# The linear block's first spread of queries moved from VectorE to GpSimd, with a new order of turns

**Profiler page.** The page is one execution under the profiler, slowest core; times in us unless marked ns, Lnnn a source line. Parts: engine busy times, 40 slices in busy tenths (PEclk is TensorE's granted clock), DMA queues, the critical chain, the costliest instruction groups (busy, mean ns, idle before and its releaser), DMA issues.

```text
span 1935.3 us, 40692 instructions
## 1 busy us (share of the span) xinstructions
PE 1849.8 (96%) x14976; PEld 1405.8 (73%) x14976; DVE 1569.2 (81%) x4819; ACT 1068.5 (55%) x2572; POOL 715.2 (37%) x1073
## 2 busy tenths in 40 slices
PE   6999999999999999999999999999999999999998
PEld 4568865878758787587875878658786687866877
DVE  7977899668996789967899678996789867899675
ACT  3356655565465654656545565455654556546563
POOL 3633255322552225422254222542226422264221
PEclk8999999999999999999999999999999999999999
DMA  7010100101000010010100101001010010100101
GB/s 232 2 38 24 56 20 2 38 25 57 18 12 31 21 57 18 12 38 17 55 18 13 37 28 50 12 14 37 28 54 7 14 36 28 54 7 14 36 27 36
DMA packets 60341, 64.02 MB, mean 33 GB/s; under 512 B 17116, under 2 KB 42224, under 8 KB 60144
## 3 DMA queue, kind: packets, MB, share of 16 engines
q1 hardware_dynamic: 55536, 57.24, 8.9%
q10 hardware_dynamic: 4608, 4.20, 0.6%
HBM read 19.43 MB, written 4.19 MB: 12 GB/s over the span
## 4 chain that ended last, share of the span: by engine, by line
PE 60%; DVE 25%; issue 9%; POOL 4%; ACT 2%; DMA 0%; SPq 0%; POOLq 0%; DVEq 0%; ACTq 0%
PE psum L938 11%; PE psum L849 7%; PE psum L950 6%; PE psum L907 5%; PE psum L916 5%; PE psum L890 5%; PE psum L839 4%; DVE big L993 4%; PE psum L872 4%; PE psum L696 3%; DVE V L1005 2%; PE psum L856 2%; PE psum L823 1%; PE psum L897 1%; POOL zz L526 1%
## 5 line engine op out<-in xcount | busy, mean ns | idle before, releaser
L409 POOL TENSOR_TENSOR rstd<-ve,mhalf 128x1 f32<-128x1 f32 x192 | 106.3, 554 | 739.6 <-DVE ve L1207 482.6
L938 PE MATMUL psum<-hT,w 128*128 128x128 f32 x2560 | 325.3, 277 | 3.7 <-DVE big L1224 2.8
L938 PEld LDWEIGHTS psum<-hT,w 128*128 128x128 f32 x2560 | 304.4, 191 | 23.2 <-issue 15.6
L557 ACT ACTIVATE big<-big,gr 128x256 f32<-128x256 f32 (+1 forms) x512 | 294.3, 579 | 25.0 <-DVE gr L1171 23.8
L526 POOL TENSOR_TENSOR zz<-zz,mhalf 128x16 f32<-128x16 f32 x64 | 186.4, 2913 | 144.9 <-DVE zz L1125 144.9
L849 PE MATMUL psum<-wqkv,hT 128*128 128x512 f32 x512 | 231.5, 595 | 0.0
L557 ACT ACT_TABLE_LOAD x172 | 220.7, 1283 | 3.8 <-PEq L1254 0.8
L557 ACT ACTIVATE big<-psum 128x512 f32<-128x512 f32 (+2 forms) x192 | 135.7, 720 | 139.6 <-PE psum L849 134.3
L1165 DVE CUSTOM_DVE_ANT_0 big<-psum,band 128x256 f32<-128x256 f32 (+1 forms) x512 | 186.9, 402 | 28.2 <-issue 26.7
L557 ACT ACTIVATE hT<-psum 128x256 f32<-128x256 f32 x128 | 49.0, 383 | 240.3 <-PE psum L830 131.7
L950 PE MATMUL psum<-w,big 128*128 128x256 f32 x768 | 178.2, 382 | 3.5 <-DVE big L1224 3.1
(11 more groups left out here) (143 smaller groups left out, 3702.2 us busy)
## 6 DMA issues: line engine op xcount, KB each, us to landing
K<-K SPq DMA_DIRECT2D x64, 256.0 KB, 2.4
V<-V SPq DMA_DIRECT2D x64, 256.0 KB, 2.5
K<-x SPq DMA_DIRECT2D x32, 128.0 KB, 2.3
x<-x SPq DMA_DIRECT2D x32, 128.0 KB, 2.3
out<-V ACTq DMA_DIRECT2D x32, 128.0 KB, 1.8
w<-w SPq DMA_DIRECT2D x6, 640.0 KB
hT<-X SPq DMA_DIRECT2D x64, 56.0 KB, 1.9
wqkv<-wqkv SPq DMA_DIRECT2D x2, 1536.0 KB
```

What stands on the lines that cost most here:

```text
L409: g.tensor_tensor(rstd[u][:, :], ve[u][:, :], mhalf[:, 0:1], ALU.pow).then_inc(*I(u, name))
L557: return nc.scalar.activation(out_, in_, func, **kw)
L938: ins = mm(S[:, c + n * P:c + (n + 1) * P], w1_s[l][:, k, o + j * P:o + (j + 1) * P], hT[u][:, k, 1:P + 1], start=k == 0, stop=k == KD - 1)
```

**Timings so far.**

- median of 3 runs: 1938.06 us (1937.13 to 1938.07)
- the profiled execution: 1937.04 us, span 1935.3 us
- TensorE (PE) busy: 1849.8 us, 96%
- VectorE (DVE) busy: 1569.2 us, 81%
- ScalarE (ACT) busy: 1068.5 us, 55%
- GpSimd (POOL) busy: 715.2 us, 37%
- chain that ended last: PE 60%, DVE 25%, issue 9%, POOL 4%, ACT 2%

**Task.**

```python
X = layernorm(x)
Q = (X @ q1_w.T).reshape(b, l, H, d)            # H = 16, d = 16
K = (X @ k1_w.T).reshape(b, l, H, d)
V = X.reshape(b, l, H, d)
W = K[..., :, None] * V[..., None, :]
...
Wc = cumsum(W * R / Gc, axis=1) * Gc
O1 = einsum('blhd,blhde->blhe', Q, Wc)          # first read-out
E = V[:, 1:] - O1[:, :-1]
Qm = leaky(-Q[:, :-1] / 4); K2 = sigmoid(X[:, :-1] @ k2_w.T / 16 * 0.02)
O2 = einsum('blhd,blhde->blhe', Qm, cumsum(K2[..., :, None] * E[..., None, :], axis=1))
out = (O1 + O2) @ c_proj_w.T
```

**Change tried.**

`bd1` becomes a turn of GpSimd in stage `ln0`, behind `ln0_rstd`, and waits for ScalarE's `QT`. The turn of VectorE in stage `qT` is gone, and TensorE's `s1a` waits for GpSimd in its place. VectorE's wait for the constants in the first chunk moves to `s1a`. The strings of turns of all five engines and the points where they begin are new; GpSimd's has four letters more, VectorE's four fewer. The work of each other turn is unchanged.

```diff
--- before.py
+++ after.py
@@ -53,7 +53,7 @@
                       "h2T", "w1g", "w1a", "w1g2", "w1a2", "w2"])]
 ACT_STEPS = ["XT", "QT", "QmT", "KT", "K2T", "Ktok", "egate", "lnG", "eL", "GcT", "K2tok",
              *layered(["hT", "v", "sq", "qT", "kT", "e0", "e1", "e2", "e3", "p0", "p2", "rdT", "h2T", "gelu", "gelu2"])]
-DVE_STEPS = ["ln0_stats", "ln0_agg", "ln0_eps", "X", "Qm", "bd1", "K2T_1", "K2T",
+DVE_STEPS = ["ln0_stats", "ln0_agg", "ln0_eps", "X", "Qm", "K2T_1", "K2T",
              "rdot", "rsum", "gsum", "e1", "sig", "G", "R", "A1a", "A1b",
              "Lmin", "Lclip", "Gc", "rGc", "u", "O1", "dS1", "En",
              "A2a", "A2b", "O", "dS2", "lnc_stats", "lnc_agg", "lnc_eps", "lnc", "mid_x",
@@ -62,7 +62,7 @@
                        "m3", "nb3", "p1", "p3", "rden", "oT", "x", "st_a", "st_b", "ln_agg", "ln_eps", "hn",
                        "hid", "hid2", "x2"]),
              "lnf_stats", "lnf_agg", "lnf_eps", "lnf", "out"]
-POOL_STEPS = ["XT_halo", "ln0_rstd", "gdot", "XT_keep", "O1_halo", "gcb", "Vu", "acc", "bd2", "O1_keep", "E1", "S1", "E2", "S2",
+POOL_STEPS = ["XT_halo", "ln0_rstd", "bd1", "gdot", "XT_keep", "O1_halo", "gcb", "Vu", "acc", "bd2", "O1_keep", "E1", "S1", "E2", "S2",
               "lnc_rstd", "lnz_rstd",
               *layered(["halo", "keep", "rnorm", "rdb", "ln_rstd", "xb2"]), "lnf_rstd"]
 
@@ -76,24 +76,24 @@
 
 THREADS = {"A": 0, "B": 1, "C": 2, "D": 3}
 PERIOD = {
-    "sp": "BBDDDCDAAAACCCBBBBDDDDADAAACACCBCBDBBCACA",
-    "pool": "DCCACDCDCBAACBDBBAAACBDCDDCCDDADACBCAAAACDCABCBBBCDBBBBBACDBBDADDACACDBABACCBABCDDBABCADDDDA"
-          "CDBAAADBAC",
-    "act": "BAAACCADCCABACDBCACDCABBCBBBBACCBDBDDAAACDCBDCDBDDDABCDACAADAACCCCBCBBADACDBDBDBBDABDBCABCDA"
-          "CBDADADCABDCCDBDABDACABAAACCBACBDCCADBDCCBABBBADBDADBDDDCBDCCAAD",
-    "pe": "DBAADBCACABCADBBDCADBDCADCADBCABBADBCCACCDCABCACADCDDABAADCBCDCDBBDABBDDBACBDCABCDBADACCDAAB"
-          "CCBBDCACADADBDDBDBDCADBBDCAABBCCACDABBDCADACBDCADABCCBDDBABBADBCDACBDAABCAABDAACCDDACBCDDBCD"
-          "ABCABCAABDABBDDACDBBCBCCCDCA",
-    "dve": "DCCDCCCAACDAAACDAACBACBDACDDCACBBCBBBDBCACAADCBBBDBCCDBCADCACDDAACDCABACACABCDDDDCDBABAADDAB"
-          "ADDCBBCCBCDCBAABCCDDABBACBCDBBABCDCCAADDBBACBBBADDBBADABBCCCDBDBBDDDACABDDCADDCBBBDAAAAACCDD"
-          "BCBCACABDAACDCACADADCBBBABCBADCCDABABDBBCDDDDCDABACBBDDCDDABADAAABCDACBB",
+    "sp": "CBDDDDAAACCCCABBBBDDDDDAAAACCCBACDBABBBAC",
+    "pool": "DAADBCBDABABACDBCADAACCDBCDDDADCCABADBAABDACCCCBBABCCDBBBBBADDBCACDAAADBDCACACBCDBBDABBDCACA"
+          "DBDDAAADBDCCCC",
+    "act": "ADABACBCADACDCCDBAABCCBDBCCBBCABBCDDBDAAABDCDCDCBADDDCAADACADACBBCACBDCADBCCDABBBADADBBCDACB"
+          "AACDBDCCDDCBDDABBDCADBACCBAAADBACCCDADBCCBBABBABACBBDDCDCDADABDA",
+    "pe": "BABDBBACDABCBDACDADCABDABDCDACDACBDCBCABCDCABACADCDBDACBACADBDCBCDCBDDBABADDCBACDBDAACADBABB"
+          "CCADACDCADBDCBCADBCAADAADBBCDADBBCACAABCDCBDCBCDCCBDADBBADBBDCBDDACBDBCAABDCCAADDAACCDBADBCC"
+          "BDACAABBAABCBABBDCBCCDCDACDA",
+    "dve": "DCCACDDCABAABDAABDBADBBBACABDCDCCDACCDACACDBCBDBDCBCABBDADCDAADCBAABAACBDCCDDCDDCCACBDDAADAD"
+          "BABCCCBCDCBAADDBBACABCBDBABAADCCDDCBBABBABCCDABABCBCBDCCADBABADBDDDCDAACABDCDBDDBABACCDCCBCB"
+          "DDAABDCCDAACADCDAACBBBBBACCDADBBCABABDDCCACBABBDDDDAABAABCAACDBBDCCD",
 }
 BEGIN = {
-    "sp": {"A": (3, 1), "B": (0, 1), "C": (2, 1), "D": (2, 1)},
-    "pool": {"A": (3, 1), "B": (23, 0), "C": (24, 0), "D": (4, 1)},
-    "act": {"A": (1, 1), "B": (35, 0), "C": (38, 0), "D": (7, 1)},
-    "pe": {"A": (1, 1), "B": (47, 0), "C": (0, 1), "D": (5, 1)},
-    "dve": {"A": (2, 1), "B": (58, 0), "C": (60, 0), "D": (8, 1)},
+    "sp": {"A": (3, 1), "B": (1, 1), "C": (1, 1), "D": (2, 1)},
+    "pool": {"A": (2, 1), "B": (24, 0), "C": (2, 1), "D": (4, 1)},
+    "act": {"A": (2, 1), "B": (36, 0), "C": (38, 0), "D": (5, 1)},
+    "pe": {"A": (2, 1), "B": (47, 0), "C": (0, 1), "D": (4, 1)},
+    "dve": {"A": (2, 1), "B": (57, 0), "C": (61, 0), "D": (5, 1)},
 }
 
 
@@ -437,6 +437,12 @@
                     yield
                     rstd_of(u, "ln0_rstd")
                     yield
+                    pool.wait_ge(act_done[u], at(act_done, u, "QT"))
+                    for t in range(LT):
+                        ins = g.tensor_tensor(head_blocks(u, t), QT[u][:, t:t + 1, 1:P + 1].to_broadcast([P, LPH, P]),
+                                              head4[:, :, None].to_broadcast([P, LPH, P]), ALU.mult)
+                    ins.then_inc(*I(u, "bd1"))
+                    yield
                 elif s == "xT":
                     pool.wait_ge(dve_done[u], at(dve_done, u, "X"))
                     if prog.first[u]:
@@ -763,7 +769,7 @@
                     ins.then_inc(*I(u, s))
                     yield
                 elif s == "s1a":
-                    pe.wait_ge(dve_done[u], at(dve_done, u, "bd1"))
+                    pe.wait_ge(pool_done[u], at(pool_done, u, "bd1"))
                     pe.wait_ge(act_done[u], at(act_done, u, "Ktok"))
                     scores(u, KT, 0).then_inc(*I(u, "s1a"))
                     yield
@@ -1018,13 +1024,6 @@
                     v.scalar_tensor_tensor(QmT[u], QT[u], -0.02 / LD ** 0.5, QmT[u], ALU.mult,
                                            ALU.max).then_inc(*I(u, "Qm"))
                     yield
-                    if prog.first[u]:
-                        dve.wait_ge(made2, MADE2)
-                    for t in range(LT):
-                        ins = v.tensor_tensor(head_blocks(u, t), QT[u][:, t:t + 1, 1:P + 1].to_broadcast([P, LPH, P]),
-                                              head4[:, :, None].to_broadcast([P, LPH, P]), ALU.mult)
-                    ins.then_inc(*I(u, "bd1"))
-                    yield
                 elif s == "kT":
                     dve.wait_ge(act_done[u], at(act_done, u, "K2T"))
                     sigmoid_of_exp(u, K2Tf[u], "K2T")
@@ -1067,6 +1066,8 @@
                     v.tensor_tensor(uu[u][:, :], gr[u][:, LH:2 * LH], rgc[u][:, :], ALU.mult).then_inc(*I(u, "u"))
                     yield
                 elif s == "s1a":
+                    if prog.first[u]:
+                        dve.wait_ge(made2, MADE2)
                     dve.wait_ge(pe_done[u], at(pe_done, u, "s1a"))
                     masked(u, 0, "A1a")
                     yield
```

**Outcome.** Slower: a run takes 2.2% more time than it did.

The changed kernel took 1980.23 us (median of 4 runs, 1979.68 to 1981.37) against 1937.6 us before: ratio 1.0221, 95% interval 1.0206 to 1.0237. It is slower by 42.6 us. The forecast was 1921 us, in a range of 1903 to 1941 us.

The account below looks back on a forecast made before the run. The prediction took TensorE to bound the kernel, with VectorE setting the pace within the linear block. From 1937.6 us before, 8 chunks x 2.1 us less TensorE idle time, 17 us, gave 1921 us, range 1903 to 1941 us.

Parts of the forecast that it names:

- That TensorE sets the pace over the period and VectorE within the linear block: Whole kernel: TensorE busy about 97% between the ramps; in the linear block, 940 to 1030 us, VectorE busy 82.42 of 90 us.
- The new order could add or take a few us at the ramps: At the kernel's ramps: the new order of turns was expected to add or take a few us.
- That a third of the 50.5 us taken off VectorE shows in the time, 17 us: Each of 8 chunks: of 6.3 us off VectorE, 2.1 us shows as less TensorE idle time, 17 us in all.
- VectorE and GpSimd get in each other's way: Spreads on GpSimd: one took between 676 and 1526 ns, read as mutual hindrance; some of VectorE's gain may go back.
- The rival named in the forecast: GpSimd's longer in-order queue delays first scores or normalizations 1.5 us per chunk, 12 us, giving 1950 us; chance of slower 0.20.

**Why the prediction was wrong.**

**Main cause: the new order of turns.** With the new order and the spread left on VectorE, the kernel took 1999.0 us, 60.7 us more than the 1938.3 us before. With the spread moved and the order of before kept, it took 1954.6 us. So with the spread on GpSimd the order makes 1980.23 - 1954.55 = 25.7 us of the measured 42.6 us, and the move 16.3 us. The two don't simply add: with the spread on VectorE the same order costs 60.7 us.

**That TensorE sets the pace over the period and VectorE within the linear block: right for TensorE, not shown for VectorE.** Call linear stretch the time from unit D's first transposes of a chunk to the end of unit B's linear block. In the changed kernel TensorE is busy for 136.1 of the 136.2 us behind it. Within it VectorE is busy for 97.6 of 109.7 us and TensorE for 99.5 us. VectorE's masked scores head TensorE's waits, but with 7.1 us less of VectorE's work the stretch is only 2.4 us shorter, and TensorE does less in it.

**"The new order could add or take a few us at the ramps": the step that failed.** The order was priced as a matter of start and end. It acts in each chunk: from one chunk of unit D to the next it is 5.3 to 8.2 us longer, and the seven distances together by 44.6 us, where the span grew by 44.3 us. In the chunk that was taken apart, 245.9 us in place of 239.8, about half of the growth is idle time of TensorE (3.1 us) and half is longer busy time for the same 1902 matmuls (3.0 us). In the linear stretch TensorE idled 10.2 us in place of 7.0 us and did 895 matmuls in place of 965; the other 70 were put behind it, where TensorE had no gaps. The longer busy time goes with TensorE's granted clock. It fell in each of the 8 chunks, in the kernel before in none of the windows of 2.5 us from 60 to 1880 us. In one of these chunks, read in windows of 2.5 us, it was 0.85 and then 0.50 after TensorE had been busy for 0.98 and 1.60 of 2.5 us, and the four matmuls there, for a unit's v, took 3.68 us. By the mean granted clock, 0.989 in place of 0.997, an estimate for all chunks is 16 us. The Trainium skill's page "TensorE: Matmul & The Clock Gate", section "HAM oscillation — how this bites in real kernels", tells of a kernel that pays for such a fall in every tile, after each of its waits for a transfer. The trace here agrees in that the fall comes back in each chunk; the longest gap on TensorE just before the fall in that chunk is 2.27 us, a wait for VectorE.

**No single wait carries it.** The longest new wait, 2.3 us per chunk for z (the normalized input of the first local-attention layer), stood behind one turn of another unit on VectorE. With those two turns swapped the kernel took 1983.3 us, and with the masked scores moved ahead too 1980.0 us; each time a wait of about the same size turned up elsewhere on TensorE. Which feature of the order costs the time stays open. The four units begin their linear blocks closer together, B 39 us behind D in place of 51 us, A 10 us in place of 21, C 23 us in place of 29. This goes together with the 70 matmuls that left the linear stretch, but isn't shown to be the cause: with B moved later by 12 us or by 3 us the kernel took 2329 and 2318 us, a loss of another kind with idle time all over the chunk, and A and C were never moved.

**That a third of the 50.5 us taken off VectorE shows in the time, 17 us: wrong by its sign in the old order.** The move alone cost 16.3 us. The forecast named that VectorE and GpSimd get in each other's way, and put no price on it. With the move alone, VectorE's busy time fell by 14.5 us and not by 50.5 us: four groups of its operations grew by 24.6 us, one on 16 columns from 232 to 530 ns each. One of these started 0.06 us behind a spread on GpSimd and took 1.01 us. The page "SBUF — State Buffer" of the Trainium skill, section "Who interferes with whom", states that some forms of VectorE's instructions, tensor_scalar among them, can contend with GpSimd for one shared pair of ports, which the first to issue holds for its whole instruction while the other waits. The trace agrees: three of the four groups that grew are tensor_scalar, while the masked scores, with one input in PSUM, kept their 1216 ns (1217 with the move alone). In the new order the same move did save 18.8 us, 14.7 us of it as less TensorE idle time. That is close to the 17 us of the forecast, but partly by luck, as the forecast rested on the order of before; the worth of the move hangs on what stands around it.

**The rival named in the forecast** was a longer queue on GpSimd at 1.5 us per chunk, 12 us. With the move alone in the order of before, the trace shows this wait: once per chunk TensorE's scores started about 0.1 us behind the end of GpSimd's second spread, which had come later, after 7.3 us of waiting in 8 chunks. The whole move cost 16.3 us there. Another part goes with the granted clock: it fell in four chunks, which took 242.7 to 242.8 us, where the others in the steady part took 240.1 to 241.4 us and the kernel before 239.7 us. How the 16.3 us divide between GpSimd's queue, VectorE's slower operations and the clock wasn't separated by a run. In the changed kernel itself the wait of 7.3 us isn't there. The rival that won, a worse order in each chunk, wasn't named at all.

**What to carry to other kernels.**

When a change comes with a new static order for several engines, price the order as a change of its own, over each chunk and not at the ramps, and separate the two by running each alone: here the same move cost 16 us in one order and saved 19 us in the other. In this dense schedule a wait that was taken away came back elsewhere, both times that it was tried; so count what the bounding engine gets done in a stretch (here 895 matmuls in 109.7 us against 965 in 112.1 us) before chasing waits. The work moved from VectorE to GpSimd wasn't saved in full, 14.5 of 50.5 us in one order and 19.2 us in the other: look at VectorE's operations that will run beside it, and at what waits for GpSimd's next turns.

**What the runs showed of the hardware.**

The order of turns was worth far more than the work moved: with the same work per turn, one unit's turns 3 us later made 2317.9 us of 1981.2 us, 17%, and TensorE busy for 85% of the span in place of 95%. TensorE's granted clock fell to its lower level in the middle of a kernel that keeps it busy for 95% of the span, in each of the 8 chunks of the changed kernel: 0.50 in the 2.5 us that followed 5 us in which it had been busy for 2.6 us, with 0.85 in the second half of these 5 us. In the kernel before every window of 2.5 us from 60 to 1880 us has 1.00. A VectorE operation on 16 columns that took 0.17 us with GpSimd idle took 1.01 us when it started 0.06 us behind a GpSimd spread, and ended with the first of the spread's two instructions.
